# Other PSUM banks for three steps of a window attention, and its TensorE program as a loop over two strips

## The chip, the cores and the metric

The kernel runs on one core of a Trainium2 chip. A time is the device time of one execution in microseconds (us); the time before is the median of three runs, 776.12 us (775.72 to 779.28). The engines of a core run programs of their own and meet at semaphores: TensorE (PE; its weight loads are listed apart as PEld), VectorE (DVE), ScalarE (ACT), GpSimd (POOL) and SyncE (SP), which issues DMAs.

## The reference

The input is an image batch of 4x64x64 pixels with 64 channels, seen as 256 rows. First comes an attention along each row with a residual. Then the part that the change touches: a layer norm, windows of 8x8 pixels (64 tokens), and in each window two attentions with 8 heads of 8 channels, one over the tokens and one over the windows' real Fourier transform along the tokens:

```
a, v = _attn_scores(xw, qkv_w, qkv_b)
a = jax.nn.softmax(a + bias[None], axis=-1)
out = jnp.einsum('bhnm,bhmd->bhnd', a, v)
xf = jnp.fft.rfft(xw, axis=-2, norm='ortho')
...
af = jax.nn.softmax(af, axis=-1)
outf = jnp.einsum('bhnm,bhmd->bhnd', af, vf)
...
xa = (out + xr) @ proj_w.T + proj_b
```

`xr` is the inverse transform of `outf`. After a residual come a second layer norm and an MLP with a GELU.

## The kernel before

Three stages follow each other, each with one program for each engine: `row_attention`, `window_attention` and `mlp`. All work is cut into 32 strips of 8 image rows. The change lies in `window_attention`, where a strip `s` is four units `u`: units 0 and 1 are the token attention, 2 and 3 the Fourier one, and each unit has half of the heads (`gp = u % 2`).

A unit runs through four engine steps. TensorE computes the scores (line 803, ahead of them a bias by line 793 in units 0 and 1) into two of the four score banks of PSUM: banks 0 and 1 in even units, 2 and 3 in odd ones. VectorE takes the negated maximum (886 in units 0 and 1; 890 and 895 in units 2 and 3) and subtracts it (902, `below_max`). TensorE turns the result (816, `turn`). ScalarE takes exponentials (1056). TensorE multiplies with the values (832, `attend`), in tiles of 32 columns of the weights. VectorE divides by the sums (`normalize`, 918 to 930).

Beside this the strips ahead are prepared, on TensorE between the units' steps: `transform` (tokens and their transform, 708 and 711), `queries` and `keys` (719 to 721), `values` (743), `const_scores` (756), and of the strip behind `inverse` (772) and `project` (779). All of these write one PSUM bank, number 7 (`ps_m`), so each waits until ScalarE or VectorE has emptied the bank of the one before; for example `queries` waits for the values that ScalarE moves out by line 1040 (`v_ready`).

The order on each engine is written out by hand in that engine's `body`; nothing schedules it. Every engine has its own instruction stream. VectorE, ScalarE, GpSimd and SyncE go through the strips with `each_strip`: two strips written out, a loop of 14 turns with two strips each, two strips written out. TensorE's `body` is written out for all 32 strips:

```
for s in range(STRIPS):
    body(s, s % 2)
```

In a loop, the strip number is a register, so a wait for a count that depends on it needs register instructions ahead of it.

Of the kernel before, what the change touches and what calls it, by code (L numbers as in the profile page):

```python
# [533 lines left out]
def window_attention(nc, bank, K, xw, mv, rstd, qs, ks, vw, bias_f, stats2):  # L534
# [10 lines left out]
    with ExitStack() as ctx:  # L545
# [39 lines left out]
        ps_pt = [bank[:, 4 + t, :] for t in range(2)]  # L585
        ps_o = bank[:, 6, 0:16 * NV]
        ps_m = bank[:, 7, :]

        bias_split, prepared = sem("bias_split"), sem("prepared1")
        centred_ready = sem("centred_ready")  # L590
# [110 lines left out]
        def _(pe):  # L701
            def transform(t):

                wait(pe, xhat_ready, t + 1)
                wait(pe, cs_ready, t)
# [10 lines left out]
            def project_in(n):  # L716

                cols = slice(n * 128, (n + 1) * 128)
                pe.matmul(ps_m, wqk_upper[:, cols], xc_upper[:, :], start=True, stop=False)  # L719
                pe.matmul(ps_m, wqk_lower[:, cols], xc_upper[:, :], start=False, stop=False)  # L720
                return pe.matmul(ps_m, wqk_upper[:, cols], xc_lower[:, :], start=False, stop=True)  # L721

            def queries(t):
                wait(pe, xc_lower_ready, t + 1)
                if not isinstance(t, int) or t > 1:
                    wait(pe, v_ready, t * 2)
                project_in(0).then_inc(q_made, 1)

            def keys(t):
                wait(pe, q_ready, t + 1)  # L730
                project_in(1).then_inc(k_made, 1)

            def values(t, par):

                if isinstance(t, int) and t == 0:
                    wait(pe, k_ready, 1)
                elif exists(t, 1):
                    wait(pe, tokens_ready, (t + 2) * 3)
                else:
                    wait(pe, cs_ready, STRIPS)  # L740
                for n in range(4):
                    beta, a = n // 2, n % 2
                    last = pe.matmul(ps_m[:, n * 128:(n + 1) * 128], xc[:, par, beta, a * 128:(a + 1) * 128],  # L743
                                     K["wv1"], start=True, stop=True)
                last.then_inc(v_made, 1)

            def const_scores(t):
                if isinstance(t, int) and t == 1:
                    wait(pe, k_ready, 2)
                if isinstance(t, int) and t == 2:  # L750
                    wait(pe, k_ready, 3)
                wait(pe, x2_ready, t - 2)
                for q in range(2):
                    for a in range(2):
                        col = 256 + (2 * a + q) * N
                        last = pe.matmul(ps_m[64 * a:64 * a + 64, q * 16:(q + 1) * 16], qf[:, col:col + N],  # L756
                                         K["bk1_heads"], start=True, stop=True)
                last.then_inc(cs_made, 1)

            def inverse(t, par):  # L760

                wait(pe, on_ready, (t + 1) * 2)

                if exists(t, 3):
# [5 lines left out]
                for q in range(2):  # L770
                    for beta in range(2):
                        last = pe.matmul(ps_m[:, q * 128:(q + 1) * 128], on[:, par, beta, q * 128:(q + 1) * 128],  # L772
                                         K["idft"][:, beta * 128:(beta + 1) * 128], start=beta == 0, stop=beta == 1)
                last.then_inc(y_made, 1)

            def project(t):
                wait(pe, y_ready, t + 1)
                for q in range(2):
                    last = pe.matmul(ps_m[:, q * 128:(q + 1) * 128], yt[:, q * 128:(q + 1) * 128], K["proj_w"],
                                     start=True, stop=True)  # L780
                last.then_inc(proj_made, 1)

            def scores(t, par, u):
# [3 lines left out]
                if u == 0:  # L787
                    wait(pe, q_spread[par], dmas_done(t, par, 2, 8))
                    wait(pe, k_spread[par], dmas_done(t, par, 2, 4))
                wait(pe, below_ready, unit - 1)  # L790
                if beta == 0:
                    for h2 in range(2):
                        pe.matmul(ps_s(u, h2), jrev16[:, :],
# [26 lines left out]
            def attend(t, par, u):  # L820
                unit = t * UNITS + u
                beta, gp = u // 2, u % 2
                if u == 0:
                    wait(pe, v_ready, (t + 1) * 2)
                if gp == 0:
                    wait(pe, on_ready, t * 2 + beta)
                for h2 in range(2):
                    wait(pe, probs_ready, unit * 2 + h2 + 1)
                    for tile in range(4):
                        head = tile * 4 + 2 * gp + h2  # L830
                        for c in range(4):
                            last = pe.matmul(ps_o[32 * c:32 * c + 32, head * NV:(head + 1) * NV],  # L832
                                             probs_t[:, u % 2, h2, tile * 128 + 32 * c:tile * 128 + 32 * c + 32],
                                             vw[:, par, beta * 2 + c // 2, head, :], start=True, stop=True)
                    last.then_inc(attended, 1)

            pe.wait_ge(prepared, 3)
# [1 line left out]
            for t in range(2):  # L839
# [7 lines left out]
                    wait(pe, v_ready, 2)  # L847
                const_scores(t)
            pe.wait_ge(bias_split, 6)
            scores(0, 0, 0)  # L850

            def body(s, par):
# [142 lines left out]
        def _(act):  # L995
# [17 lines left out]
            def queries(t):  # L1013
                wait(act, q_made, t + 1)
                wait(act, q_lower, t)
                wait(act, cs_made, t)
                act.activation(qf[:, :], ps_m, ACT.Identity, bias=bq_s[:, 0:1], scale=SCALE / W_SCALE).then_inc(q_ready, 1)  # L1017

            def query_upper(t, par):
                wait(act, q_ready, t + 1)  # L1020
# [23 lines left out]
            def const_scores(t, par):  # L1044
                wait(act, cs_made, t + 1)
                wait(act, cdiff_ready, t - 1)
                act.activation(ncs[:, par, :, :].rearrange("p g (x q) -> p q x g", q=2),  # L1047
                               ps_m[:, 0:32].rearrange("p (q x g) -> p q x g", q=2, x=4), ACT.Copy, scale=-1.0
                               ).then_inc(cs_ready, 1)

            def exponentials(t, u):
# [6 lines left out]
            def inverse_out(t):  # L1058

                wait(act, y_made, t + 1)  # L1060
                wait(act, proj_made, t)
                act.activation(yt[:, :], ps_m[:, 0:256], ACT.Copy).then_inc(y_ready, 1)

            def const_probs(t):
                wait(act, cdiff_ready, t + 1)
# [334 lines left out]
```

## Time and profile before

| | |
|---|---|
| median of three runs | 776.12 us |
| the profiled execution's own time | 778.3 us |
| its span, first to last instruction | 776.6 us |
| row attention, first norm and start of the windows | 0 to about 203.7 us |
| windows, the 14 turns of the other engines' loops | 203.7 to about 644 us |
| last two strips of the windows | 644 to 677 us |
| second norm and MLP | 677 to 776.6 us |
| PE busy / DVE busy over the span | 676.1 us (87%) / 579.7 us (75%) |

The profile gives for each engine its busy time, for idle time what ended it ("issue" is time in which an engine waited for nothing that the profile shows), and the time at which each instruction starts. TensorE's matmuls overlap, so the distance from one step's start to the next is a better measure than the busy time.

### The profile page before, as it was taken

Reading aid. Unit: us, or ns where it says so; the run is one execution under the profiler, and the core shown is the slowest. Engines: PE = TensorE matmul, PEld = TensorE weight load, DVE = VectorE, ACT = ScalarE, POOL = GpSimd, SP = SyncE. Lnnn points to the kernel's source line nnn. Section 1 sums busy time; section 2 is a strip of 40 time slices with the busy share of each in tenths; the row PEclk is TensorE's granted clock in tenths of the full one; section 3 lists DMA queues with packets and bytes.
Section 4 is the critical chain, followed back from the end, with each engine's and each line's share of the span. In section 5 each row is a group of like instructions: output and inputs, shape, how many; then the busy total and the mean of one; then the engine's idle time right before and its main releaser. Section 6 shows DMA issues by size and latency. Waiting matters only on the chain. (4 is left out here: it accounts for less than half of the span.)

```text
span 776.6 us, 43536 instructions
## 1 busy us (share of the span) xinstructions
PE 676.1 (87%) x17238; PEld 508.3 (65%) x17238; DVE 579.7 (75%) x1480; ACT 484.4 (62%) x1003; POOL 288.1 (37%) x363
## 2 busy tenths in 40 slices
PE   7899995359999999998999898999999798689996
PEld 6567663237777777776777677777777677545543
DVE  1488887517888888887888777788888788677663
ACT  3455553246776767676767676676767575368885
POOL 6345554343334323432343224232343221025543
PEclk9999997558999999999999999999999999979999
DMA  3345453022322322232223222222223222002222
GB/s 96 84 107 119 108 129 81 11 65 57 75 52 68 68 65 52 68 72 60 53 66 77 56 52 67 51 64 68 52 68 74 58 51 52 3 10 51 51 50 57
DMA packets 95989, 49.84 MB, mean 64 GB/s; under 512 B 66152, under 2 KB 94824, under 8 KB 95848
## 3 DMA queue, kind: packets, MB, share of 16 engines
q1 hardware_dynamic: 92776, 44.45, 25.0%
q0 software_dynamic: 3072, 3.20, 1.8%
q8 instruction: 126, 2.06, 1.1%
q14 instruction: 15, 0.12, 0.1%
HBM read 9.81 MB, written 8.42 MB: 23 GB/s over the span
## 5 line engine op out<-in xcount | busy, mean ns | idle before, releaser
L1056 ACT ACTIVATE probs_t<-bank 128x512 f32<-128x512 f32 x256 | 138.9, 594 | 44.1 <-PE bank L816 43.3
L902 DVE TENSOR_TENSOR below_max<-bank,nmax 128x1024 f32<-128x1024 f32 x128 | 156.7, 1224 | 8.4
L816 PE MATMUL bank<-consts_a_sb,below_max 128*128 128x128 f32 x1024 | 138.4, 278 | 22.4 <-DVE below_max L902 17.0
L816 PEld LDWEIGHTS bank<-consts_a_sb,below_max 128*128 128x128 f32 x1024 | 114.8, 142 | 33.5 <-DVE below_max L902 20.3
L886 DVE TENSOR_REDUCE nmax<-bank 128x16 f32<-128x1024 f32 x64 | 78.0, 1219 | 62.9 <-PE bank L803 62.8
L832 PEld LDWEIGHTS bank<-v,probs_t 128*32 128x32 f32 x8192 | 86.1, 111 | 34.0 <-issue 20.4
L832 PE MATMUL bank<-v,probs_t 128*32 128x18 f32 x8192 | 101.0, 187 | 6.8 <-issue 4.8
L692 POOL TENSOR_TENSOR q_parts<-q,q_parts 128x512 f16<-128x512 f32 x32 | 37.0, 1157 | 181.9 <-ACT q_parts L1022 181.9
L890 DVE TENSOR_REDUCE tile_max<-bank 128x16 f32<-128x1024 f32 x64 | 77.8, 1215 | 3.9 <-PE bank L803 3.5
L688 POOL TENSOR_TENSOR tokens_lower<-tokens_c,tokens_upper 128x512 f16<-128x512 f32 x32 | 37.1, 1159 | 109.3 <-ACT tokens_upper L1010 109.1
L803 PEld LDWEIGHTS bank<-k_rows,q_rows 32*64 32x64 f16 x4096 | 44.1, 107 | 36.2 <-issue 34.3
L803 PE MATMUL bank<-k_rows,q_rows 32*64 32x64 f16 x4096 | 59.4, 195 | 5.3 <-issue 5.1
L266 POOL DMA_DIRECT2D xw<-x_rows x64 | 38.0, 597 | 50.9 <-DMA x_rows<-x 43.3
L1040 ACT ACTIVATE v<-bank 64x512 f32<-64x512 f32 x64 | 40.4, 632 | 11.7 <-PE bank L743 10.9
L1017 ACT ACTIVATE q<-bank,bq_scaled 128x512 f32<-128x512 f32 x32 | 22.0, 687 | 37.0 <-PE bank L721 37.0
L1047 ACT ACTIVATE const_scores<-bank 128x32 f32<-128x32 f32 x32 | 7.3, 227 | 56.0 <-PE bank L756 56.0
L514 ACT ACTIVATE q<-bank,consts_a_sb 128x256 f32<-128x256 f32 x32 | 15.1, 473 | 43.0 <-PE bank L392 43.0
L1190 POOL TENSOR_TENSOR xhat_parts<-xhat,xhat_parts 128x256 f16<-128x256 f32 x32 | 21.5, 673 | 54.1 <-DVE xhat_parts L1279 53.8
L1310 ACT ACTIVATE hidden<-bank,fc_offset 128x512 f32<-128x512 f32 x64 | 40.4, 686 | 0.8 <-PE bank L1234 0.6
L719 PE MATMUL bank<-tokens_upper,wqk_upper 128*128 128x512 f16 x64 | 25.4, 397 | 17.6 <-ACT v L1040 8.5
L772 PE MATMUL bank<-consts_b_sb,attended_n 128*128 128x128 f32 x256 | 38.1, 292 | 2.6 <-DVE attended_n L930 1.4
L695 POOL TENSOR_TENSOR k_parts<-k,k_parts 128x512 f16<-128x512 f32 x32 | 37.2, 1161 | 7.3 <-ACT k_parts L1032 3.0
(136 smaller groups left out, 1389.7 us busy)
## 6 DMA issues: line engine op xcount, KB each, us to landing
k_rows<-k_parts SPq DMA_DIRECT2D x128, 128.0 KB, 2.8
q_rows<-q_parts SPq DMA_DIRECT2D x128, 64.0 KB, 2.1
x_in<-x_rows SPq DMA_DIRECT2D x32, 128.0 KB, 2.4
x_rows<-x SPq DMA_DIRECT2D x32, 128.0 KB, 2.5
q_rows<-q_parts SPq DMA_DIRECT2D x128, 32.0 KB, 2.3
out<-y SPq DMA_DIRECT2D x96, 32.0 KB
xw<-x_rows POOLq DMA_DIRECT2D x64, 32.0 KB, 2.3
xw<-x_rows SPq DMA_DIRECT2D x64, 32.0 KB
```

The lines of the kernel that those rows point to most:

```text
L266: engine.dma_start(xw[:, bass.ds(i, 1), k * C:(k + 1) * C].rearrange("p s c -> p (s c)"), x1_cols[bass.ds(i, 1), k, :, :, :].rearrange("s ...
L695: pool.tensor_tensor(k_parts[:, par, 2, :], kf[:, :], k_parts[:, par, 0, :], ALU.subtract).then_inc(k_lower, 1)
L772: last = pe.matmul(ps_m[:, q * 128:(q + 1) * 128], on[:, par, beta, q * 128:(q + 1) * 128], K["idft"][:, beta * 128:(beta + 1) * 128], sta ...
L803: last = pe.matmul(ps_s(u, h2)[64 * a:64 * a + 64, out_col:out_col + N], qs[rows, par, tile, col:col + N], ks[rows, par, tile, col:col + N ...
L816: last = pe.transpose(ps_pt[h2][:, n * 128:(n + 1) * 128], below[:, u % 2, h2, n * 128:(n + 1) * 128], K["ident"])
L832: last = pe.matmul(ps_o[32 * c:32 * c + 32, head * NV:(head + 1) * NV], probs_t[:, u % 2, h2, tile * 128 + 32 * c:tile * 128 + 32 * c + 32 ...
L886: dve.tensor_reduce(nmax[:, u, :, :].rearrange("p h n -> p (h n)"), ps_pair(u), AX_X, ALU.max, negate=True).then_inc(nmax_ready, 1)
L890: dve.tensor_reduce(tmax[:, :, :].rearrange("p h n -> p (h n)"), ps_pair(u), AX_X, ALU.max, negate=True).then_inc(tmax_ready, 1)
L902: dve.tensor_tensor(below[:, u % 2, :, :].rearrange("p h (n j) -> p (h n) j", j=N), ps_pair(u), nmax[:, u, :, :].rearrange("p h n -> p (h ...
L1040: act.activation(vw[rows, par, :, :, q * (HD + 1):q * (HD + 1) + HD] .rearrange("p n m d -> p (n m) d"), ps_m[rows, :].rearrange("p (n d) ...
L1056: act.activation(probs_t[:, u % 2, h2, :], ps_pt[h2], ACT.Exp).then_inc(probs_ready, 1)
L1310: act.activation(act_h[:, 1 - slot, chunk, :], ps_h(1 - slot, chunk), ACT.Gelu, bias=b1[:, chunk:chunk + 1], scale=1 / W_SCALE).then_inc(h ...
```

## The change

Three steps write other banks than bank 7: `queries` writes bank 0 (`ps_q`), `const_scores` a part of bank 1 (`ps_c`), `inverse` a part of bank 2 (`ps_i`). These are score banks, so each of the three now waits until VectorE's subtraction has read the running unit out of that bank (`below_ready`), and the scores that come next into the bank wait until ScalarE has moved the step's result out (`q_ready`, `y_ready`, `cs_ready`). The waits for bank 7 are set anew: `keys` has the wait for the values that `queries` had, `project` the one that `inverse` had.

TensorE's `body` goes through `each_strip` like the other engines'. And `attend` uses tiles of 64 columns in even units (8 matmuls for each of the two `h2` in place of 16) and of 32 in odd ones.

```diff
+        ps_q, ps_c, ps_i = bank[:, 0, :], bank[:, 1, 0:32], bank[:, 2, 0:256]
...
             def queries(t):
                 wait(pe, xc_lower_ready, t + 1)
                 if not isinstance(t, int) or t > 1:
+                    wait(pe, below_ready, (t - 2) * UNITS + 3)
+                project_in(0, ps_q).then_inc(q_made, 1)
+
+            def keys(t):
+                if not isinstance(t, int) or t > 1:
                     wait(pe, v_ready, t * 2)
-                project_in(0).then_inc(q_made, 1)
-
-            def keys(t):
-                wait(pe, q_ready, t + 1)
-                project_in(1).then_inc(k_made, 1)
+                project_in(1, ps_m).then_inc(k_made, 1)
...
             def inverse(t, par):
 
                 wait(pe, on_ready, (t + 1) * 2)
+                wait(pe, below_ready, (t + 2) * UNITS if exists(t, 1) else STRIPS * UNITS)
...
                 wait(pe, below_ready, unit - 1)
+                if u == 0 and exists(t, -2) and exists(t, 1):
+                    wait(pe, q_ready, t + 2)
+                if u == 1 and exists(t, -2):
+                    wait(pe, y_ready, t - 1)
+                if u == 2 and exists(t, -1) and exists(t, 1):
+                    wait(pe, cs_ready, t + 2)
...
+                rows = 64 if gp == 0 else 32
...
-                        for c in range(4):
-                            last = pe.matmul(ps_o[32 * c:32 * c + 32, head * NV:(head + 1) * NV],
-                                             probs_t[:, u % 2, h2, tile * 128 + 32 * c:tile * 128 + 32 * c + 32],
-                                             vw[:, par, beta * 2 + c // 2, head, :], start=True, stop=True)
+                        for lo in range(0, 128, rows):
+                            last = pe.matmul(ps_o[lo:lo + rows, head * NV:(head + 1) * NV],
+                                             probs_t[:, u % 2, h2, tile * 128 + lo:tile * 128 + lo + rows],
+                                             vw[:, par, beta * 2 + lo // N, head, :], start=True, stop=True)
...
-            for s in range(STRIPS):
-                body(s, s % 2)
+            each_strip(pe, body)
```

TensorE before, in unit 2 of a strip: queries (719 to 721), the turn (816), keys, and the attention on the values (832).

```order
L719 MATMUL bank<-tokens_upper,wqk_upper 128x512 [waits v_ready1,tokens_lower_ready]
L720 MATMUL bank<-tokens_upper,wqk_lower 128x512
L721 MATMUL bank<-tokens_lower,wqk_upper 128x512
L816 MATMUL bank<-consts_a_sb,below_max 128x128 [waits probs_ready1,below_max_ready]
L816 MATMUL bank<-consts_a_sb,below_max 128x128 x3
L816 MATMUL bank<-consts_a_sb,below_max 128x128 [waits probs_ready1]
L816 MATMUL bank<-consts_a_sb,below_max 128x128 x3
L719 MATMUL bank<-tokens_upper,wqk_upper 128x512 [waits q_ready1]
L720 MATMUL bank<-tokens_upper,wqk_lower 128x512
L721 MATMUL bank<-tokens_lower,wqk_upper 128x512
L832 MATMUL bank<-v,probs_t 32x18 [waits probs_ready1,on_ready]
L832 MATMUL bank<-v,probs_t 32x18 x15
```

TensorE after, the same place in the loop; the lines are ten higher or less (722 to 724, 825, 842), and the rows of line 62 are register instructions for a wait.

```order
L722 MATMUL bank<-tokens_upper,wqk_upper 128x512 [waits below_max_ready]
L723 MATMUL bank<-tokens_upper,wqk_lower 128x512
L724 MATMUL bank<-tokens_lower,wqk_upper 128x512
L62 ISA [waits below_max_ready]
L825 MATMUL bank<-consts_a_sb,below_max 128x128 [waits probs_ready1]
L825 MATMUL bank<-consts_a_sb,below_max 128x128 x3
L825 MATMUL bank<-consts_a_sb,below_max 128x128 [waits probs_ready1]
L825 MATMUL bank<-consts_a_sb,below_max 128x128 x3
L62 REGISTER_ALU
L722 MATMUL bank<-tokens_upper,wqk_upper 128x512 [waits v_ready1]
```

The order of the steps is the same; the wait for the values has gone from the queries to the keys, the queries wait for the subtraction of their own unit, and register instructions stand between. The attention that follows there:

```order
L62 REGISTER_ALU [waits on_ready]
L842 MATMUL bank<-v,probs_t 64x18 [waits probs_ready1]
L842 MATMUL bank<-v,probs_t 64x18 x7
L62 REGISTER_ALU
L842 MATMUL bank<-v,probs_t 64x18 [waits probs_ready1]
L842 MATMUL bank<-v,probs_t 64x18 x7
```

It has 16 matmuls of 64 columns where 32 of 32 columns stood.

## Rows read from the trace of the kernel before

**Rows 1.** Stretches: length; busy us (count) PE, PEld, DVE, ACT, POOL; clock; DMA; GB/s.
```profile
45.00:112.00 67.00, 64.58 (x1138) 46.35 (x1138) 54.07 (x351) 37.68 (x119) 37.33 (x59) 1.00 0.51 116
...
234.00:644.00 410.00, 374.23 (x11965) 303.37 (x11964) 339.45 (x547) 280.23 (x548) 141.67 (x157) 1.00 0.27 62
```

**Rows 2.** Waits from 234 to 644 us: who waited for whom, us, times, longest.
```profile
DVE nmax L886 <- PE bank L803: 35.5, 26, 3.3
...
PE bank L719 <- ACT v L1040: 7.6, 17, 0.5
...
DVE total L923 <- issue: 7.3, 13, 0.6
...
PE bank L803 <- issue: 4.6, 5, 1.9
PE bank L816 <- issue: 4.3, 4, 2.4
PE bank L832 <- issue: 2.7, 7, 1.0
```

**Rows 3.** Timeline of PE, 295.5 to 327.5 us: start, duration, instructions, idle before.
```profile
302.10 1.09 PE L816 MATMUL bank<-consts_a_sb,below_max 128*128 128x128 f32 x8 [0.92 <-DVE below_max L902]
...
305.63 0.38 PE L719 MATMUL bank<-tokens_upper,wqk_upper 128*128 128x512 f16 x1 [0.51 <-ACT v L1040]
...
316.35 0.45 PE L803 MATMUL bank<-k_rows,q_rows 32*64 32x64 f16 x32
317.09 1.09 PE L816 MATMUL bank<-consts_a_sb,below_max 128*128 128x128 f32 x8 [0.29 <-issue]
...
319.68 0.46 PE L803 MATMUL bank<-k_rows,q_rows 32*64 32x64 f16 x32
320.62 0.38 PE L719 MATMUL bank<-tokens_upper,wqk_upper 128*128 128x512 f16 x1 [0.49 <-ACT v L1040]
```

**Rows 4.** Timeline of DVE, the same stretch.
```profile
303.42 1.22 DVE L902 TENSOR_TENSOR below_max<-bank,nmax 128x1024 f32<-128x1024 f32 x1
...
309.72 1.22 DVE L886 TENSOR_REDUCE nmax<-bank 128x16 f32<-128x1024 f32 x1 [1.37 <-PE bank L803]
...
316.95 1.21 DVE L890 TENSOR_REDUCE tile_max<-bank 128x16 f32<-128x1024 f32 x1
...
318.93 1.22 DVE L902 TENSOR_TENSOR below_max<-bank,nmax 128x1024 f32<-128x1024 f32 x1
...
324.70 1.22 DVE L886 TENSOR_REDUCE nmax<-bank 128x16 f32<-128x1024 f32 x1 [1.14 <-PE bank L803]
```

**Rows 5.** Timeline of DVE: line 923 where a turn of DVE's loop begins.
```profile
236.70 0.19 DVE L923 SCALAR_TENSOR_TENSOR total<-const_prob,bank 128x32 f32<-128x32 f32 x1 [0.59 <-issue]
...
298.53 0.19 DVE L923 SCALAR_TENSOR_TENSOR total<-const_prob,bank 128x32 f32<-128x32 f32 x1 [0.56 <-issue]
...
329.10 0.19 DVE L923 SCALAR_TENSOR_TENSOR total<-const_prob,bank 128x32 f32<-128x32 f32 x1 [0.56 <-issue]
...
614.38 0.19 DVE L923 SCALAR_TENSOR_TENSOR total<-const_prob,bank 128x32 f32<-128x32 f32 x1 [0.56 <-issue]
```

**Rows 6.** DMA queue for instructions: 234 to 644 us, then 45 to 112 us.
```profile
q8 instruction: 94, 1.54, 1.6%
...
q8 instruction: 1, 0.02, 0.1%
```

**Rows 7.** Timeline of weight loads: one attend step, one step of const_scores.
```profile
408.71 0.64 PEld L832 LDWEIGHTS bank<-v,probs_t 128*32 128x32 f32 x64
...
406.68 0.31 PEld L756 LDWEIGHTS bank<-consts_b_sb,q 128*64 128x64 f32 x8
```

**Rows 8.** Groups by line: busy us, mean ns of one, idle before.
```profile
L832 PEld LDWEIGHTS bank<-v,probs_t 128*32 128x32 f32 x8192 | 86.1, 111 | 34.0 <-issue 20.4 <-ACT probs_t L1056 1.7
...
L756 PEld LDWEIGHTS bank<-consts_b_sb,q 128*64 128x64 f32 x256 | 10.4, 141 | 4.6 <-ACT k L1027 1.7 <-ACT v L1040 1.7
```

**Rows 9.** Timeline of ScalarE ahead of the first strip.
```profile
155.88 0.69 ACT L1027 ACTIVATE k<-bank,consts_b_sb 128x512 f32<-128x512 f32 x1 [0.89 <-PE bank L721]
```

More of the change, by code:

```diff
@@ L704, in transform @@
                 wait(pe, xhat_ready, t + 1)
-                wait(pe, cs_ready, t)
+                if isinstance(t, int) and t <= 2:
+                    wait(pe, cs_ready, t)
+                wait(pe, x2_ready, t - 3)
                 for q in range(2):
@@ L714, in transform, with project_in @@
                 last.then_inc(tokens_made, 1)
-            def project_in(n):
+            def project_in(n, ps):
                 cols = slice(n * 128, (n + 1) * 128)
-                pe.matmul(ps_m, wqk_upper[:, cols], xc_upper[:, :], start=True, stop=False)
-                pe.matmul(ps_m, wqk_lower[:, cols], xc_upper[:, :], start=False, stop=False)
-                return pe.matmul(ps_m, wqk_upper[:, cols], xc_lower[:, :], start=False, stop=True)
+                pe.matmul(ps, wqk_upper[:, cols], xc_upper[:, :], start=True, stop=False)
+                pe.matmul(ps, wqk_lower[:, cols], xc_upper[:, :], start=False, stop=False)
+                return pe.matmul(ps, wqk_upper[:, cols], xc_lower[:, :], start=False, stop=True)
             def queries(t):
@@ L739, in values @@
                 else:
-                    wait(pe, cs_ready, STRIPS)
+                    wait(pe, x2_ready, t - 2)
                 for n in range(4):
@@ L747, in const_scores @@
             def const_scores(t):
[L748 to L752, printed above, removed]
+                wait(pe, q_ready, t + 1)
+                if not isinstance(t, int) or t > 1:
+                    wait(pe, below_ready, (t - 1) * UNITS + 1)
                 for q in range(2):
@@ L755, in const_scores @@
                         col = 256 + (2 * a + q) * N
-                        last = pe.matmul(ps_m[64 * a:64 * a + 64, q * 16:(q + 1) * 16], qf[:, col:col + N],
+                        last = pe.matmul(ps_c[64 * a:64 * a + 64, q * 16:(q + 1) * 16], qf[:, col:col + N],
                                          K["bk1_heads"], start=True, stop=True)
@@ L762, in inverse, with project @@
                 wait(pe, on_ready, (t + 1) * 2)
+                wait(pe, below_ready, (t + 2) * UNITS if exists(t, 1) else STRIPS * UNITS)
+                for q in range(2):
+                    for beta in range(2):
+                        last = pe.matmul(ps_i[:, q * 128:(q + 1) * 128], on[:, par, beta, q * 128:(q + 1) * 128],
+                                         K["idft"][:, beta * 128:(beta + 1) * 128], start=beta == 0, stop=beta == 1)
+                last.then_inc(y_made, 1)
+            def project(t):
+                wait(pe, y_ready, t + 1)
                 if exists(t, 3):
@@ L769, in inverse @@
                     wait(pe, x2_ready, t)
[L770 to L777, printed above, removed]
                 for q in range(2):
@@ L849, in _ @@
             pe.wait_ge(bias_split, 6)
+            pe.wait_ge(cs_ready, 2)
             scores(0, 0, 0)
@@ L1016, in queries @@
                 wait(act, cs_made, t)
-                act.activation(qf[:, :], ps_m, ACT.Identity, bias=bq_s[:, 0:1], scale=SCALE / W_SCALE).then_inc(q_ready, 1)
+                act.activation(qf[:, :], ps_q, ACT.Identity, bias=bq_s[:, 0:1], scale=SCALE / W_SCALE).then_inc(q_ready, 1)
             def query_upper(t, par):
@@ L1047, in const_scores @@
                 act.activation(ncs[:, par, :, :].rearrange("p g (x q) -> p q x g", q=2),
-                               ps_m[:, 0:32].rearrange("p (q x g) -> p q x g", q=2, x=4), ACT.Copy, scale=-1.0
+                               ps_c.rearrange("p (q x g) -> p q x g", q=2, x=4), ACT.Copy, scale=-1.0
                                ).then_inc(cs_ready, 1)
@@ L1061, in inverse_out @@
                 wait(act, proj_made, t)
-                act.activation(yt[:, :], ps_m[:, 0:256], ACT.Copy).then_inc(y_ready, 1)
+                act.activation(yt[:, :], ps_i, ACT.Copy).then_inc(y_ready, 1)
             def const_probs(t):
```

## The prediction

> **What bounds the kernel now.** I read the busy time by stretch first. From 234 to 644 us, 13.4 turns of two strips, PE has work in flight for 374 of 410 us and DVE for 339, at the full clock of 2.4 GHz [rows 1]. No engine is idle for long, so the waits come next. The largest wait of DVE is for the scores of unit 0: 35.5 us in 26 strips [rows 2]. The timelines of two strips show why: it is one ring, half on PE and half on DVE [rows 3, 4]. At 302.10 PE gets the subtraction of unit 1 and runs turn, values, attend, scores, queries, turn, keys, attend and scores without a pause but one, of 0.51 us at 305.63. Only then DVE can take the maximum of the next strip's unit 0 at 309.72, after 1.37 us idle. From there DVE works until the next strip's unit 1 is subtracted, and PE goes on at 317.09. So 7.6 us of PE and 7.4 of DVE make a strip. The one pause is queries waiting for ScalarE to empty bank 7 (0.51 and 0.49; 7.6 us in 17 strips [rows 2]).
>
> The second cost is PE idle for nothing that the profile shows: 4.6, 4.3 and 2.7 us ahead of scores, turn and attend, 16 times, longest 2.4 us [rows 2]. DVE's loop gives the period: a turn without such a stall takes 329.10 - 298.53 = 30.57 us, and the mean of 12 turns is (614.38 - 236.70) / 12 = 31.47 [rows 5]. So stalls cost 0.90 us a turn. What they are shows in the DMA queue for instructions: 94 packets in that stretch [rows 6], 1.54 MB / 94 = 16 KB each. PE and PEld have 23,929 records there [rows 1], 255 for a packet; the other engines are in loops. So PE's written-out program is fetched one packet every 4.4 us, and a late one stops PE.
>
> **The loop.** In the row attention PE already loops: from 45 to 112 us it made 2,276 records [rows 1], 9 packets' worth, with one packet fetched [rows 6]. That body is small: four strips with 32 matmuls each, each at most four records, so 512 records or two packets and a part. A loop of that size is kept and costs no fetch. The new body is larger. A turn has 23,929 x 30.57 / 410 = 1,784 records now. The wide tiles take away 64 matmuls in two strips; a matmul has two passes with a load and a multiplication each (64 loads for the 32 matmuls of an attend [rows 7]), so 256 records go and 1,528 stay: 6.0 packets, 6.5 with register instructions. I take it that this is kept too. Then 13 of the 14 turns need no fetch: -13 x 0.90 = -11.7 us. The first turn and the four written-out strips keep theirs. The branch and the register instructions have no row on PE in this stage; on DVE such a place costs 0.56 us a turn [rows 2, 5]. PE's falls in the same place, ahead of unit 1's scores, in the strip in which PE later waits 0.92 us for DVE [rows 3], which hides most of it, so I take 0.1 (0 to 0.56), and 0.07 a strip for the register instructions behind the subtraction's wait (0 to 0.2).
>
> **The wide tiles.** Their nearest row is const_scores, 64 columns and 16 moved. Its 8 loads take 0.31 us, the last alone 0.14, so 3 rounds of two side by side take 0.17: 0.057 a round. An attend has 64 loads in 0.64 us, the last alone 0.11: 15 rounds of four in 0.53, 0.035 a round [rows 7, 8]. Both need 16 rounds, so an even unit costs 16 x 0.022 = +0.36 us. If a step instead costs by the number of its matmuls, half of the 0.64 us goes: -0.32. I take +0.36, the row that has the new shape. The Trainium skill has a rule for the other end: TensorEngine Tiling (Array Packing), section Instruction Overhead, says that each matmul has about 60 cycles of overhead, whatever few columns it moves. By it the 32 records saved would be worth 32 x 25 = 0.8 us, an estimate. The trace does not follow: 64 loads pass in 0.64 us, 10 ns each [rows 7].
>
> Unit 2's attend lies in PE's half of the ring: +0.36 a strip. Unit 0's lies beside DVE. There PE started scores at 316.35 and was free some 0.37 later, 316.72; 0.36 more is 317.08, when turn started anyway (317.09 [rows 3]). But those scores then end 0.36 later too, and DVE's maximum of unit 2, which started at 316.95 [rows 4], begins about 0.3 later. In the other strip of the pair the 0.92 us cover both.
>
> **The banks.** Queries no longer wait for the values; they wait for unit 2's subtraction, in the same bank. In the first strip it ends at 303.42 + 1.22 = 304.64, before PE is through the scores, so all 0.51 go. In the second it ends at 320.15; PE is through the scores at 319.68 + 0.38 = 320.06, so queries start at 320.2 and not 320.62, 0.42 gained; with the maximum 0.3 late, 0.12. Inverse stands behind the scores that DVE waits 1.37 us for, when unit 3's subtraction is done: nothing. Const_scores stands ahead of a turn that waits for the same subtraction, behind a whole attend and scores; if it had to wait, its 0.3 us [rows 7] would come on top (0 to 0.3, I take 0). Scores that now wait for what ScalarE moves out have a turn and an attend of PE between, which hide it: nothing; without them it would be a pause of some 0.5 us as the one at 305.63. What is queued behind the waiting queries is the turn of the same unit, which waits for the same subtraction. Keys have v_ready, past by then.
>
> A turn of two strips: first -0.51 + 0.36 + 0.07 = -0.08; second -0.12 + 0.36 + 0.07 = +0.31, and 0.1 for the branch. Sum +0.3, times 14 turns +4.2, and +0.6 for the four strips outside. Ahead of the first strip keys(0) no longer waits for q, and ScalarE's 0.89 us idle goes [rows 9]; strip 1's gain is taken back by the new wait for const_scores ahead of the first scores: -0.9.
>
> **Sum.** -11.7 + 4.2 + 0.6 - 0.9 = -7.8 us, against the profiled execution (778.3 us, span 776.6) 770.5. That execution lies 2.2 us over the median of 776.1; carried to it, 768.3, so I say 769.
>
> **Rivals.**
>
> *The loop is not kept (slower).* If PE keeps fewer packets than the body's six or seven, every branch back finds its first packet gone. No row shows a kept loop over three packets, and none shows one dropped. A turn then pays a fetch with nothing ahead of it: between the mean stall, 0.7 us, and the longest, 2.4 [rows 2], on top of the stalls of now. With 2.0: 13 x 2.0 + 4.2 + 0.6 - 0.9 = +30, 806 us; with 0.7, 789. It decides from the packet count: about 94 again, in place of some 7. The Trainium skill, Runtime: NRT & Kernel Launch, section Instruction fetch mechanics, speaks for this: a taken branch to a target outside a window of two pages forces a fetch and a stall. The row attention's loop, three packets long and without fetches, speaks against it.
>
> *The wide tiles take it back (slower).* If queries gain nothing, since unit 2's subtraction slides with the late scores in both strips, a strip costs +0.36 + 0.3 + 0.07 = 0.73: 32 x 0.73 - 11.7 - 0.9 = +11, 787 us. The 0.92 us of cover in every second strip speak against it.
>
> *The fetches were hidden anyway.* If half of the stalls lies in DVE's half of the ring or in the pause of queries, -6 + 4 = -2: 774 to 776. That the turn of 30.57 us has an issue wait of 0.29 in it [rows 3] speaks for it, the mean of 31.47 against.
>
> *Both gain.* With tiles priced by count, a strip gains 0.32 + 0.45 in PE's half; DVE has 1.1 to 1.4 us of idle to give there [rows 4], but other waits end some of it, so I put 0.5: -32 x 0.5 - 11.7 - 0.9 = -28.6, 748 us. The 0.057 us of a 64-column round speak against it.
>
> **Chances.** The forecast 0.52; loop not kept 0.11; wide tiles 0.12; fetches hidden 0.15; both gain 0.10. Less than 0.5% (3.9 us) is about what a measurement here can't tell from no change. Under 772.2: nearly all of the forecast (0.49), the last rival, some of the third (0.03): 0.62. Slower, over 780: the two slower rivals, less 0.02 that falls short: 0.21. The same: 0.17. The range leaves out the far side of the first and last rival: 755 to 788. The forecast's own range is 763 to 773.
>
> **What would show it.** Right: some 7 packets in the instruction queue in the loop's turns, not 94; idle of PE by "issue" in scores, turn and attend near zero in the loop; DVE's turns all within 0.3 us of each other, near 30.9; no wait of queries for ScalarE's v; the loads of an attend in even units some 1.0 us long, in odd ones 0.64. Wrong: a PE gap at the branch in each turn with a packet in it; DVE's wait for the scores of unit 0 grown beyond 1.4 us a strip; or attend no longer with wide tiles.

## The result, and the profile after

The changed kernel takes 759.85 us (median of 8 runs, 757.54 to 760.29), the kernel before 777.37 beside it (8 runs, 775.72 to 781.28): a ratio of 0.9764 [0.9742, 0.9785]. The direction was forecast, the size was not: -7.8 us by the sum, -17.5 measured. 759.85 lies in the range of 755 to 788, but under the 763 to 773 that the forecast gave itself. Ratios, here and below, are of the undisturbed runs of both kernels alone, with a 95% interval. The profiled execution took 762.15 us, 16.1 less than the one of before.

The first rows are from the page of the changed kernel and from its stretches (length; busy us and count of PE, PEld, DVE, ACT, POOL; clock; DMA; GB/s).

```profile
span 760.6 us, 40083 instructions
...
q8 instruction: 28, 0.46, 0.3%
```

```profile
45.00:112.00 67.00, 63.69 (x1116) 45.69 (x1120) 53.20 (x345) 36.76 (x116) 36.46 (x57) 1.00 0.51 113
234.00:644.00 410.00, 401.89 (x10786) 333.50 (x10773) 354.76 (x577) 285.26 (x561) 140.86 (x156) 1.00 0.25 60
```

Against [rows 1] the row attention is as it was. In the window attention PE has work in flight for 402 of 410 us, where it was 374: it hardly pauses now. Next stands the DMA in 234 to 620 us, where the kernel before fetched 88 of the 94 instruction packets of [rows 6]: the only queue left is that of the data.

```profile
q1 hardware_dynamic: 28183, 23.78, 25.9%
```

So after its first turn the loop fetches nothing. The waits of the same stretch (us, times, longest) answer [rows 2]:

```profile
DVE nmax L896 <- PE bank L812: 26.1, 25, 1.1
...
PE bank L802 <- issue: 4.3, 13, 0.3
...
PE bank L825 <- DVE below_max L912: 2.7, 13, 0.3
```

DVE waits less for the scores of unit 0 (26 us, 35.5 in the slightly longer stretch of [rows 2]). PE's three long lines of "issue" are gone, and so is the wait of queries for ScalarE's v. What is left for "issue" comes 13 times, 0.3 us each, ahead of the scores of one unit: the branch of the loop, whose own record of 0.2 us stands there in the trace. DVE's loop gives the length of a turn. First the summary of its line in the kernel before and in the changed one (shortest, median and longest duration in ns, first and last start), then two single starts of the changed kernel.

```profile
L923 DVE SCALAR_TENSOR_TENSOR total<-const_prob,bank x27: 186/189/189, 236.7 to 645.9; 128x32 f32<-128x32 f32 x27
```

```profile
L933 DVE SCALAR_TENSOR_TENSOR total<-const_prob,bank x27: 186/189/189, 236.0 to 629.1; 128x32 f32<-128x32 f32 x27
```

```profile
266.26 0.19 DVE L933 SCALAR_TENSOR_TENSOR total<-const_prob,bank 128x32 f32<-128x32 f32 x1 [0.56 <-issue]
...
599.22 0.19 DVE L933 SCALAR_TENSOR_TENSOR total<-const_prob,bank 128x32 f32<-128x32 f32 x1 [0.55 <-issue]
```

27 starts are 13 turns: 409.2 us before, 393.1 after, so all of the 16.1 us lie here. A turn is (599.22 - 266.26) / 11 = 30.27 us, against 31.47 on average and 30.57 without a stall before [rows 5]. The stall of 0.90 us is gone, as forecast. But the turn was to grow by 0.3 us from 30.57; it shrank by 0.30. This 0.6 us, 14 times, is 8.4 us: all of the miss of the profiled execution (762.15 where the sum gave 770.5), and most of the 9.7 us between the medians.

The timeline of PE in two strips (start, duration, instructions, idle before) answers [rows 3]:

```profile
302.75 0.44 PE L812 MATMUL bank<-k_rows,q_rows 32*64 32x64 f16 x32
303.12 0.39 PE L722 MATMUL bank<-tokens_upper,wqk_upper 128*128 128x512 f16 x1
...
303.78 1.04 PE L825 MATMUL bank<-consts_a_sb,below_max 128*128 128x128 f32 x8
304.65 0.38 PE L722 MATMUL bank<-tokens_upper,wqk_upper 128*128 128x512 f16 x1
...
305.39 1.11 PE L842 MATMUL bank<-v,probs_t 128*64 128x18 f32 x32
306.44 0.60 PE L802 MATMUL bank<-bias,jrev 128*128 128x512 f16 x2
...
317.54 0.44 PE L812 MATMUL bank<-k_rows,q_rows 32*64 32x64 f16 x32
318.01 0.39 PE L722 MATMUL bank<-tokens_upper,wqk_upper 128*128 128x512 f16 x1
```

And the same stretch of the kernel before, first strip, with rows that [rows 3] left out:

```profile
304.69 0.44 PE L803 MATMUL bank<-k_rows,q_rows 32*64 32x64 f16 x32
305.63 0.38 PE L719 MATMUL bank<-tokens_upper,wqk_upper 128*128 128x512 f16 x1 [0.51 <-ACT v L1040]
...
306.28 1.04 PE L816 MATMUL bank<-consts_a_sb,below_max 128*128 128x128 f32 x8
307.22 0.39 PE L719 MATMUL bank<-tokens_upper,wqk_upper 128*128 128x512 f16 x1
```

From the start of the scores to the start of queries it was 0.94 us in both strips (304.69 to 305.63, and 319.68 to 320.62 in [rows 3]); it is 0.37 in the first and 0.47 in the second. From the turn to keys (the second group of the projection) it was 0.94 and is 0.87: keys had a wait of 0.07 too, which no idle time showed. From an even unit's attend to what follows it is 1.05 us. The loads of one attend, wide and narrow, answer [rows 7], and the groups by line answer [rows 8]:

```profile
305.39 1.01 PEld L842 LDWEIGHTS bank<-v,probs_t 128*64 128x64 f32 x32 [0.42 <-ACT probs_t L1066]
...
302.07 0.64 PEld L842 LDWEIGHTS bank<-v,probs_t 128*32 128x32 f32 x64
```

```profile
L842 PEld LDWEIGHTS bank<-v,probs_t 128*64 128x64 f32 x2048 | 65.8, 139 | 18.6 <-ACT probs_t L1066 11.9 <-issue 3.3
...
L842 PEld LDWEIGHTS bank<-v,probs_t 128*32 128x32 f32 x4096 | 44.0, 111 | 9.6 <-ACT probs_t L1066 1.0 <-issue 0.5
```

A 64-column load takes 139 ns as that of constant scores did (141), a step 1.01 us where 1.0 was forecast. DVE's maximum of the next unit 0 waits 1.05 us now, against 1.37 in [rows 4]. ScalarE's first k no longer follows an idle time, as forecast from [rows 9]:

```profile
152.63 0.69 ACT L1037 ACTIVATE k<-bank,consts_b_sb 128x512 f32<-128x512 f32 x1
```

### The profile page after: what moved, and what is told of

The parts are those of the page before. It is cut to its first block and busy times, and to the rows that moved or that the text cites. A ratio compares the mean times of both kernels' runs of the same rounds, so it can differ in the third digit from the quotient of the medians.

```text
span 760.6 us, 40083 instructions
## 1 busy us (share of the span) xinstructions
PE 694.4 (91%) x15190; PEld 533.1 (70%) x15190; DVE 578.6 (76%) x1480; ACT 482.9 (63%) x1003; POOL 288.2 (38%) x363
## 5 line engine op out<-in xcount | busy, mean ns | idle before, releaser
L842 PEld LDWEIGHTS bank<-v,probs_t 128*64 128x64 f32 (+1 forms) x6144 | 109.8, 120 | 28.3 <-ACT probs_t L1066 12.8
L842 PE MATMUL bank<-v,probs_t 128*64 128x18 f32 (+1 forms) x6144 | 123.2, 196 | 2.2 <-ACT probs_t L1066 1.9
L812 PE MATMUL bank<-k_rows,q_rows 32*64 32x64 f16 x4096 | 57.8, 195 | 1.0 <-issue 1.0
L1050 ACT ACTIVATE v<-bank 64x512 f32<-64x512 f32 x64 | 40.4, 631 | 12.6 <-PE bank L747 11.8
L802 PE MATMUL bank<-bias,jrev 128*128 128x512 f16 x128 | 39.5, 391 | 6.0 <-issue 5.7
L1281 DVE TENSOR_SCALAR xhat<-xw,mean_var,rstd 128x64 f32 (+1 forms) x128 | 35.0, 321 | 4.6 <-issue 4.6
```

Of the source, the lines that this page charges most:

```text
L802: pe.matmul(ps_s(u, h2), jrev16[:, :], bias16[:, 2 * gp + h2, :, :, :].rearrange("p x q j -> p (x q j)").unsqueeze(1) .broadcast_to([128, ...
L812: last = pe.matmul(ps_s(u, h2)[64 * a:64 * a + 64, out_col:out_col + N], qs[rows, par, tile, col:col + N], ks[rows, par, tile, col:col + N ...
L842: last = pe.matmul(ps_o[lo:lo + rows, head * NV:(head + 1) * NV], probs_t[:, u % 2, h2, tile * 128 + lo:tile * 128 + lo + rows], vw[:, par ...
L1050: act.activation(vw[rows, par, :, :, q * (HD + 1):q * (HD + 1) + HD] .rearrange("p n m d -> p (n m) d"), ps_m[rows, :].rearrange("p (n d) ...
```

## The experiments

The turn is the measure in all of them: the 27 starts of DVE's line, first to last, divided by 13. In kernels whose loop is kept the turns agree with each other within 0.05 us (but for the last, 0.4 shorter), while the times of the kernel before ranged from 768 to 787 us over these runs. Unless another count is given, a ratio is against the kernel before on the same chip.

**Is it the loop?** The changed kernel with PE's second attention written out strip by strip.

```
-            each_strip(pe, body)
+            for s in range(STRIPS):
+                body(s, s % 2)
```

> The changed kernel with TensorE's program written out for all 32 strips again; banks and wide tiles stay. Theory (the loop is worth the late fetches and nothing else): a turn without a stall stays at the 30.27 us of the changed kernel, and stalls come back in proportion to the packets, 6.0 a turn against 7.0 before: 0.90 x 6 / 7 = 0.77 us a turn, so 760 + 13 x 0.77 = 770 us, with some 80 packets from 234 to 620 us. Rival (the gain is all from banks and tiles, the fetches were hidden): 760 us.

Measured: 761.52 us (4 runs), 0.9813 [0.9722, 0.9905]. The rival's time held, and the theory's 770 did not. The packets are back, 80 from 234 to 620 us, but PE's stalls are nearly gone (3 of at most 0.8 us ahead of scores). The instruction queue, PE's waits in that stretch and DVE's line:

```profile
q8 instruction: 80, 1.31, 1.4%
```

```profile
PE bank L825 <- DVE below_max L913: 6.7, 13, 0.6
...
PE bank L812 <- issue: 1.2, 3, 0.8
```

```profile
L934 DVE SCALAR_TENSOR_TENSOR total<-const_prob,bank x27: 186/188/190, 234.1 to 628.8; 128x32 f32<-128x32 f32 x27
```

A turn is 30.36 us, and 30.24 where nothing stalls, against 30.24 in the changed kernel by the same count. So with banks and tiles as they are the loop is worth about 0.1 us a turn, not 0.9.

**Is it the tiles?** The kernel before with the 64-column tiles alone, written out.

```
+                rows = 64 if gp == 0 else 32
...
-                        for c in range(4):
+                        for lo in range(0, 128, rows):
```

> The kernel before with the 64-column tiles alone: old banks, TensorE written out strip by strip. Theory A (packets of instructions follow one another by 3.3 us at the least, and fewer instructions a turn let them come in time, so that wide tiles take most of the fetch stalls away by themselves): about 90 packets in the second stage, hardly a stall ahead of a scores or turn step, a turn of 31.3 to 31.5 us as in the looped kernel with old banks (31.33), 774 to 777. Rival (the step of the prediction by which only the loop ends the fetch stalls): a clean turn of 30.57 + 0.72 and a stall of 0.90 in each, 32.2 a turn, 786 to 788.

Measured: 777.27 us (10 runs), 0.995 [0.9914, 0.9986]. Packets and stalls from 234 to 620 us, and DVE's line:

```profile
q8 instruction: 77, 1.26, 1.4%
```

```profile
PE bank L803 <- issue: 1.0, 2, 0.5
PE bank L833 <- issue: 0.6, 2, 0.4
```

```profile
L924 DVE SCALAR_TENSOR_TENSOR total<-const_prob,bank x27: 186/189/189, 238.7 to 645.8; 128x32 f32<-128x32 f32 x27
```

31.32 us a turn, as the theory had it. The wide tiles end nearly all stalls by themselves and cost what the stalls had cost.

**Loop and tiles, old banks.** The kernel before with the loop and the wide tiles; queries, constant scores and inverse stay in bank 7.

```
+                rows = 64 if gp == 0 else 32
...
-            for s in range(STRIPS):
-                body(s, s % 2)
+            each_strip(pe, body)
```

> The kernel before with the loop and the wide tiles, all seven steps in bank 7. Theory (the new banks are worth the wait of queries for the values, 0.57 us, and a hidden wait of keys for q, 0.07, in every strip): a turn is 30.27 + 2 x 0.64 = 31.55 us, all alike, 760 + 14 x 1.28 = 778 us. Rival (the banks are worth what the prediction gave them, 0.63 us a turn): 760 + 14 x 0.63 = 769 us.

Measured: 774.56 us (10 runs), 0.9981 [0.9941, 1.0022]. DVE's line, and the pause of queries from 234 to 620 us:

```profile
L923 DVE SCALAR_TENSOR_TENSOR total<-const_prob,bank x27: 186/188/189, 238.2 to 645.0; 128x32 f32<-128x32 f32 x27
```

```profile
PE bank L719 <- ACT v L1040: 10.0, 24, 0.4
```

31.29 us a turn, 31.33 in the steady ones: with the tiles wide, the loop takes only 0.03 off the average turn. That lies between the 31.55 and the 30.9 (30.27 + 0.63) of the two forecasts. Loop and tiles together move this kernel by nothing that can be measured; the banks on top of them give 31.33 - 30.27 = 1.06 us a turn.

**The banks alone.** The kernel before with the three new banks, 32 columns, written out.

```
+        ps_q, ps_c, ps_i = bank[:, 0, :], bank[:, 1, 0:32], bank[:, 2, 0:256]
...
-                project_in(0).then_inc(q_made, 1)
+                    wait(pe, below_ready, (t - 2) * UNITS + 3)
+                project_in(0, ps_q).then_inc(q_made, 1)
```

> The kernel before with the new banks alone: written out, 32 columns. Theory (0.64 us a strip off PE's half, and DVE's 1.1 to 1.4 us of idle can shrink by it): a turn without a stall is 30.57 - 1.28 = 29.3 us, stalls of 0.9 us a turn stay: 777 - 14 x 1.28 = 759 us. The prediction's step (0.63 us a turn): 768 us. Rival (the wait only moves to the subtraction): 777 us.

Measured: 771.18 us (10 runs, 762.89 to 776.85), 0.9925 [0.9863, 0.9986]: between the 768 of the prediction's step and the 777 of the rival; the theory's 759 missed, as the stalls grew with the faster turn. PE's stalls and DVE's line:

```profile
PE bank L812 <- issue: 6.8, 6, 1.8
PE bank L842 <- issue: 2.6, 8, 0.6
PE bank L825 <- issue: 1.5, 2, 0.8
```

```profile
L934 DVE SCALAR_TENSOR_TENSOR total<-const_prob,bank x27: 186/188/190, 230.9 to 637.0; 128x32 f32<-128x32 f32 x27
```

31.24 us a turn, 29.6 in the shortest (the theory said 29.3). Without stalls the banks are worth 0.97 us (30.57 to 29.6) here also, but the faster turn stalls more: 1.6 us on average, not 0.90. This is where loop or tiles are needed.

**Which of the three banks?** Two kernels, each the changed one with a part taken back: queries alone in the new bank, and then the other two alone; each with the old waits of what goes back to bank 7.

```
-        ps_q, ps_c, ps_i = bank[:, 0, :], bank[:, 1, 0:32], bank[:, 2, 0:256]
+        ps_q, ps_c, ps_i = bank[:, 0, :], ps_m[:, 0:32], ps_m[:, 0:256]
```

```
-        ps_q, ps_c, ps_i = bank[:, 0, :], bank[:, 1, 0:32], bank[:, 2, 0:256]
+        ps_q, ps_c, ps_i = ps_m, bank[:, 1, 0:32], bank[:, 2, 0:256]
```

> The changed kernel with queries alone in their new bank; constant scores and inverse are back in bank 7 with their old waits; loop and wide tiles stay. Theory A (of the 1.06 us a turn that the banks give with loop and tiles in place, 31.33 against 30.27, queries and keys give all: the pauses of queries, 0.57 and 0.47 us, and 0.07 of keys in each strip, less what DVE's half takes back): a turn of 30.3 to 30.5 us, 760 to 763. Rival (the other two banks give half of it): 30.8 a turn, 767.

> The changed kernel with constant scores and inverse in their new banks and queries back in bank 7 behind the values; loop and wide tiles stay. Theory A (these two give nothing, as the prediction has it): a turn of 31.2 to 31.4 us as with the old banks (31.33), 773 to 776. Rival (they give half): 30.8 a turn, 767.

Measured: 757.37 us (4 runs), 0.9747 [0.9712, 0.9782], and 777.84 us (10 runs), 1.0024 [0.9996, 1.0052]. DVE's line with queries alone, then with the other two alone:

```profile
L929 DVE SCALAR_TENSOR_TENSOR total<-const_prob,bank x27: 186/189/189, 233.3 to 626.4; 128x32 f32<-128x32 f32 x27
```

```profile
L930 DVE SCALAR_TENSOR_TENSOR total<-const_prob,bank x27: 186/189/190, 241.6 to 648.4; 128x32 f32<-128x32 f32 x27
```

30.24 and 31.29 us. The bank of queries gives all of it; those of constant scores and inverse give nothing to a turn. That the kernel without them ended some 2.5 us earlier lies outside the loop (its line stands at 233.3, not 236.0, when the loop is under way). The start of this stage differs by more than that between other runs here, so whether the two banks cost something at the head stays open.

**When is a loop kept?** Four kernels with new banks and the loop, and narrower tiles. First 32 columns everywhere: 1,905 instructions in the body.

```
-                rows = 64 if gp == 0 else 32
+                rows = 32
```

> The changed kernel with tiles of 32 columns in all units; the loop's body grows by 256 records to some 7.5 packets, which lie on 8. Theory (the wide tiles lie on PE's half and cost 0.38 us a strip in unit 2, nothing else): if the larger body is kept, a turn is some 0.6 to 0.8 us shorter, 750 us. Rival (PE keeps no more than the changed kernel's body needs): every turn fetches its packets again, stalls of 0.9 us and more a turn return, 770 to 790 us.

Measured: 843.04 us (4 runs), 1.0864 [1.0746, 1.0982]; 94 packets from 234 to 620 us. The rival, dearer than it was priced. Then 64 columns in unit 0 alone, 1,777 instructions, in two places of the program:

```
-                rows = 64 if gp == 0 else 32
+                rows = 64 if u == 0 else 32
...
+            for _ in range(98):
+                pe.wait_ge(prepared, 1)
             pe.wait_ge(prepared, 3)
```

The waits ahead, which are satisfied when PE comes to them, stand in the first of the two alone.

> The changed kernel with 64 columns in the first unit of a strip alone (32 in the other three), and with waits that are already satisfied ahead of TensorE's stage, so that its looped body (1777 instructions) lies on 7 packets of instructions of 16 KB. Theory A (a body on 7 packets is kept, whatever its length): 0 instruction packets in the turns after the first, a turn of 29.9 us (30.27 less 0.33, half of what the runs with and without wide tiles differ by: 30.27 against 29.6), 13 turns x 0.33 = 4.3 us less than the changed kernel: 755 to 756. Rival B (a body is kept only well under that length): each turn fetched anew, as in the looped kernel with 32 columns everywhere (36.5 us a turn): about 835.

> The same as the run before it without the waits ahead, so that the same 1777 instructions lie across 8 packets. Theory A (the packets that the body touches decide): not kept, some 9 packets in each turn, a turn of about 36 us, about 835. Rival C (the number of instructions decides, and 1777 is short enough): kept, a turn of 29.9 us, 755 to 756, as its neighbour.

Measured: 755.48 us (4 runs), 0.9695 [0.9617, 0.9772], on 7 packets; 898.75 us (4 runs), 1.1532 [1.1438, 1.1625], on 8. The same body, 49 instructions further on in the program, differs by 143 us. The theory that the packets decide held, but its 835 us were 64 too few. PE's largest wait from 234 to 620 us, 7 packets first, then 8; and a stretch of the second's timeline:

```profile
PE bank L802 <- issue: 3.6, 13, 0.3
```

```profile
PE bank L802 <- issue: 43.3, 17, 4.4
```

```profile
318.87 1.03 PE L802 MATMUL bank<-bias,jrev 128*128 128x512 f16 x2 [3.99 <-issue]
```

The second has 85 packets in that stretch, some 9 a turn, the first none. At each branch back PE stands for 4 us, and the fetches of the turn come late after it (PE stands for 1.2 to 2.1 us more within the next scores); a turn has (759.7 - 234.3) / 13 = 40.4 us. Part of this is the clock. The second kernel's stretch of 234 to 620 us (as above: length; busy us and counts; clock; DMA; GB/s):

```profile
234.00:620.00 386.00, 319.61 (x8014) 264.50 (x8015) 244.41 (x392) 202.77 (x394) 99.54 (x110) 0.83 0.21 48
```

The granted clock is 0.83 on average, where it is 1.00 in the kernel on 7 packets. In each of the 13 turns it falls from 2.4 to 1.2 GHz at PE's pause at the branch, and it stays low for 13.7 us, in two turns for 6.8. Those two took 37.7 and 38.7 us, the other eleven 40.8 on average, so the low clock costs some 5 of the 10.5 us by which this turn is longer than 29.9 (an estimate: 2.6 us for 6.9 us of low clock, taken for all 13.7). In the kernel with 32 columns everywhere the pause is 3.4 to 4.5 us and the clock is low for 6.8 us or 3.4 a turn: its turn is shorter, 36.6 us, though its body is longer.

So where the body lies, on 7 packets or on 8 by the layout of the program, decides, not its number of instructions. The last of the four has the 64 columns in unit 2 in place of unit 0, with the waits ahead:

```
-                rows = 64 if u == 0 else 32
+                rows = 64 if u == 2 else 32
```

> The kernel with 64 columns in the first unit alone and its body on 7 packets, with the 64 columns in the third unit in place of the first. Theory A (the prediction's step: the third unit's attend lies in TensorE's half of the ring and its 0.36 us a strip count in full, the first unit's lies beside VectorE and is free): a turn as long as with both units wide, 30.2 to 30.3 us, 759 to 761. Rival (TensorE is busy through, so a wide unit costs half of it wherever it lies): 29.9 a turn as with the first unit wide, 755 to 756.

Measured: 762.69 us (4 runs), 0.9822 [0.9779, 0.9866]. DVE's line with unit 0 wide, then with unit 2 wide:

```profile
L935 DVE SCALAR_TENSOR_TENSOR total<-const_prob,bank x27: 186/189/189, 233.5 to 621.8; 128x32 f32<-128x32 f32 x27
```

```profile
L935 DVE SCALAR_TENSOR_TENSOR total<-const_prob,bank x27: 186/189/189, 235.5 to 628.7; 128x32 f32<-128x32 f32 x27
```

29.87 against 30.25 us. Unit 2's wide tiles alone bring the turn of both (30.24 us), so unit 0's are free. The prediction had them free on PE, but charged 0.3 us for the late scores behind them.

**One wide unit, written out.** The same tiles as the kernel on 7 packets, no loop.

```
-            each_strip(pe, body)
+            for s in range(STRIPS):
+                body(s, s % 2)
```

> The changed kernel, written out strip by strip, with 64 columns in the first unit of a strip alone. Theory A (stalls come where 256 instructions run in under 3.3 us): a clean turn of 29.9, and stalls between those of the written-out runs with two wide units (0.13 a turn) and with none (1.7 a turn): 0.4 to 0.9, so 30.3 to 30.8 a turn: 760 to 766. Rival (late packets are chance and cost the same with one wide unit as with two): 30.0 a turn, 757.

Measured: 761.73 us (4 runs), 0.9759 [0.968, 0.9838].

```profile
L934 DVE SCALAR_TENSOR_TENSOR total<-const_prob,bank x27: 186/189/190, 231.4 to 627.8; 128x32 f32<-128x32 f32 x27
```

30.49 us a turn, 29.6 in the short ones: with one wide unit some stalls are left, about 0.9 us a turn. Here the loop is worth 0.6, though its branch costs 0.3 in sight (29.6 to 29.9). The time forecast held; the stall itself came out at the upper end of what was expected.

**The parts that paid, together.** Queries alone in their bank, unit 0 alone wide, the body on 7 packets.

```
-        ps_q, ps_c, ps_i = bank[:, 0, :], bank[:, 1, 0:32], bank[:, 2, 0:256]
+        ps_q, ps_c, ps_i = bank[:, 0, :], ps_m[:, 0:32], ps_m[:, 0:256]
...
-                rows = 64 if gp == 0 else 32
+                rows = 64 if u == 0 else 32
...
+            for _ in range(98):
+                pe.wait_ge(prepared, 1)
```

> Queries alone in their new bank, 64 columns in the first unit alone, the looped body on 7 packets: the parts that paid, together. Theory A (the parts add up: a turn of 29.90 us from the tiles, and 2.4 us less outside the loop, as the kernel with queries alone ended 2.48 us ahead of the changed one with the same turn): 752.5 to 753.5. Rival (constant scores in bank 7 make a pause once the third unit's tiles are gone, for which the wide tiles had been the cover): a turn of 30.0 to 30.3, 755 to 758.

Measured: 754.19 us (6 runs, 752.46 to 756.81), 0.9734 [0.968, 0.9788], and 29.87 us a turn. No pause was added, but the 2.4 us outside the loop did not come through beyond the spread of the runs. It stands beside the 755.48 of the kernel with all three banks, and both lie some 5 us under the changed kernel (759.85; not run side by side with it), with a turn 0.37 us shorter.

## Why the forecast was right in its direction and wrong in its size

| us a turn of two strips | forecast | measured | from |
|---|---|---|---|
| late packets end | -0.90 | -0.9 | 31.47 to 30.57 before; no packets after |
| wide tiles | +0.72 | +0.76 | 30.57 to 31.33, tiles alone where nothing stalls |
| branch, register instructions | +0.24 | 0.00 | 31.33 to 31.33, the loop added to the tiles |
| banks | -0.63 | -1.06 | 31.33 to 30.27, the banks on top |
| sum | -0.57 | -1.2 | 14 turns: -8 and -17 |

**The banks are the step that failed:** this term, forecast at -0.63 us a turn, measured -1.06, 0.43 of the 0.63 us by which a turn was missed; the branch, put at +0.24 and not to be seen, is the rest (less 0.04 from the tiles). The prediction gave queries in the second strip 0.12 us: 0.42 gained, less 0.3 because DVE's maximum of unit 2, and behind it the subtraction that queries wait for, would begin late. The gain there is 0.94 - 0.47 = 0.47. In the first strip it is 0.57 (0.51 forecast), and keys give 0.07 in both strips, which were forecast at nothing. These are 0.35 + 0.06 + 0.14 = 0.55 more than forecast, of which 0.43 show in the turn; where the other 0.12 went was not measured.

Why the 0.3 did not arrive shows on DVE. Below are DVE and GpSimd in the second strip of the kernel before; then, of the changed one, DVE's minimum in the first strip, and DVE and GpSimd in the second.

```profile
318.20 0.69 DVE L895 TENSOR_TENSOR nmax<-tile_max,const_scores 128x16 f32<-128x16 f32 x1
...
317.70 1.16 POOL L688 TENSOR_TENSOR tokens_lower<-tokens_c,tokens_upper 128x512 f16<-128x512 f32 x1 [3.17 <-ACT tokens_upper L1010]
```

```profile
301.32 0.46 DVE L905 TENSOR_TENSOR nmax<-tile_max,const_scores 128x16 f32<-128x16 f32 x1
...
315.06 1.22 DVE L900 TENSOR_REDUCE tile_max<-bank 128x16 f32<-128x1024 f32 x1 [0.23 <-PE bank L812]
316.31 0.38 DVE L905 TENSOR_TENSOR nmax<-tile_max,const_scores 128x16 f32<-128x16 f32 x1
316.73 1.22 DVE L912 TENSOR_TENSOR below_max<-bank,nmax 128x1024 f32<-128x1024 f32 x1
...
315.50 1.16 POOL L689 TENSOR_TENSOR tokens_lower<-tokens_c,tokens_upper 128x512 f16<-128x512 f32 x1 [3.52 <-ACT tokens_upper L1020]
```

The maximum is late, as forecast (0.23 us idle ahead of it). But between it and the subtraction lies a small minimum of 128x16, and that takes 0.69 us before and 0.38 after. It ends 0.03 us behind GpSimd's tokens_lower each time (318.89 against 318.86, 316.69 against 316.66), and so it does in the second strips of all 13 turns (0.51 to 0.69 us before, 0.37 or 0.38 after). So the lateness was eaten there: the minimum had been waiting for GpSimd anyway. That the late scores cost nothing shows in the kernel with unit 2 alone wide, too, whose turn without them is the same. In the first strip the minimum waits for GpSimd only now, 0.46 us, where it took 0.17 (at 303.21 in the kernel before). Whether these 0.3 us are where the missing 0.12 went was not tested. The Trainium skill, SBUF — State Buffer, section SBUF: two separate sides, says that a VectorE operation with two SBUF inputs and a GpSimd operation that reads SBUF share one pair of ports, and that the one that starts first holds it to its end; the two ends here agree with it.

**The tiles** were right in size and in place: 0.38 us more for a wide attend against 0.36, in unit 2 alone (0.32 a strip by the written-out kernels, where a turn goes from 29.6 to 30.24; in the loop part of it covers the branch). **The branch and the register instructions** were forecast at 0.24 a turn and are not to be seen: the branch takes 0.3 us, but behind it PE waits less for the subtraction of unit 1, 2.7 us in 13 turns of the loop against 6.7 written out. That is the cover which the prediction named; it is larger than it was taken to be. So DVE's turns agree with each other, as was to be seen if the steps were right, but at 30.27 and not near 30.9.

**The fetch term was right in sum, wrong in its owner, and its sum was luck.** The prediction gave the 0.90 us to the loop. By the runs written out, the wide tiles take it away without a loop, and with both the loop is worth about 0.1. The term came out all the same, because it was counted once and the change holds both; with 32 columns everywhere this loop is not kept at all. That late packets are what stops PE shows in the traces: in the loop's turns of the kernel before and of the one with the banks alone, each of the 20 idle times of PE by "issue" over 0.4 us ends 1.25 to 1.6 us after an instruction packet has come in, while packets come some 4.4 us apart. What makes a packet late is not settled. In the written-out kernels no packet followed the one before by less than 3.3 us, but in the loop on 8 packets some came 1.1 us apart; fewer instructions in a turn mean fewer packets in about the same time (88 before, 77 with the tiles alone, from 234 to 620 us). That the packets with the shortest work in them are the late ones fits, but was not shown.

**The rival of a loop not kept** was right as a mechanism with too low a price. The changed body, 1,649 instructions on 7 packets, is kept. The prediction priced a dropped loop at 789 to 806 us; the two kernels with 8 packets took 843 and 899. Its price had 0.7 to 2.4 us for the pause at the branch, which is 4 us, and nothing for the clock that falls there. The Trainium skill, Runtime: NRT & Kernel Launch, section Instruction fetch mechanics, says that a taken branch to a page outside a window of two forces a fetch that stalls. The stall of 4 us agrees; the window does not: here a body of 7 packets branched back 13 times with no packet fetched.

## What to carry over

Before giving a stall to one part of a change, ask which other part also removes it: here loop and wide tiles each ended the late fetches, and the time came from a shared bank whose wait of 0.5 us stood in the chain of PE and DVE twice a turn. A step that is forecast to pass on its lateness passes it on only if nothing in between was waiting already; look at the small operations there whose duration is longer than elsewhere. Count a loop's instruction packets and where its body begins, since one packet more can turn a gain of 3% into a loss of 15%.

## What the runs showed of the hardware

- A loop body of PE on 7 instruction packets of 16 KB is kept with no fetch; the same 1,777 instructions across 8 cost 4 us at the branch, late fetches behind it and 13.7 us at 1.2 GHz in most turns: 40.4 us a turn in place of 29.9.
- A branch back of a kept loop leaves PE idle for 0.2 to 0.3 us.
- PE starts again 1.25 to 1.6 us after a late instruction packet has come in.
- A VectorE minimum of 128x16 takes 0.17 us, and up to 0.69 when GpSimd's operation on 128x512 is under way, ending with it.
- Column tiles of 64 go two side by side in 0.058 us a round (32 loads in 1.01 us, the last alone 0.14), tiles of 32 four side by side in 0.035. Where 18 columns are moved, the narrow ones are faster, though they are twice as many.
